# The expert stage of a small transformer layer: rounding on ScalarE, two PSUM bank pairs, a later residual sum

**Trace summary.** One profiled execution on the slowest core, in us unless ns is written; L12 is line 12 of the kernel. 1 busy time (PEld: TensorE's weight loads), 2 busy tenths in 40 slices (PEclk: granted clock), 3 DMA queues, 4 the chain that ended last, 5 costly groups with the idle time before them and its releaser, 6 DMA issues.

```text
span 293.2 us, 6016 instructions
## 1 busy us (share of the span) xinstructions
PE 262.8 (90%) x1920; PEld 236.6 (81%) x1920; DVE 234.9 (80%) x500; ACT 164.0 (56%) x305; POOL 115.7 (39%) x148
## 2 busy tenths in 40 slices
PE   0399899999999999999999859989898989898995
PEld 0187888989889898898997739979797979797994
DVE  3457677788877978788768875999999999999974
ACT  4147574985767758767595423545554636464520
POOL 5804042343351533615022333754545455454400
PEclk9999999999999999999999986999999999999999
DMA  4682712102021020110010128327373829252000
GB/s 124 197 321 72 273 55 40 37 11 66 1 38 36 2 74 0 38 36 0 0 38 0 36 82 331 109 93 235 143 248 129 280 97 293 83 179 73 1 36 36
DMA packets 11218, 28.89 MB, mean 99 GB/s; under 512 B 1376, under 2 KB 5984, under 8 KB 11200
## 3 DMA queue, kind: packets, MB, share of 16 engines
q1 hardware_dynamic: 10432, 26.44, 25.9%
q0 software_dynamic: 768, 2.23, 3.8%
HBM read 24.47 MB, written 4.19 MB: 98 GB/s over the span
## 4 chain that ended last, share of the span: by engine, by line
PE 67%; DVE 13%; issue 10%; ACT 4%; POOL 3%; DMA 1%; DVEq 0%; ACTq 0%; POOLq 0%
PE bank L1014 16%; PE bank L1015 15%; PE bank L1016 15%; DVE e_lo L960 4%; PE bank L1060 4%; PE bank L1276 3%; PE bank L1277 3%; PE bank L1107 3%; PE bank L1087 2%; DVE o_hi L986 2%; PE bank L1279 2%; PE bank L1207 2%; DVE og L983 2%; DVE v_sb L969 2%; PE bank L1138 1%
## 5 line engine op out<-in xcount | busy, mean ns | idle before, releaser
L491 POOL TENSOR_TENSOR e_lo<-raw,e_hi 128x512 fp32r<-128x512 f32 (+1 forms) x42 | 51.9, 1242 | 50.3 <-ACT e_hi L502 50.2
L1014 PE MATMUL bank<-x_hi,e_hi 128*128 (+1 forms) x176 | 51.6, 293 | 1.7 <-DVE x_lo L952 1.7
L502 ACT ACTIVATE e_hi<-raw 128x512 fp32r<-128x512 f32 (+2 forms) x96 | 45.3, 500 | 9.9 <-PE bank L1279 8.3
L1015 PE MATMUL bank<-x_lo,e_hi 128*128 (+1 forms) x176 | 50.6, 287 | 0.0
L1016 PE MATMUL bank<-x_hi,e_lo 128*128 (+1 forms) x176 | 50.5, 287 | 0.0
L664 ACT ACTIVATE am<-bank 128x256 f32<-128x256 f32 (+1 forms) x48 | 18.4, 384 | 48.2 <-PE bank L1016 48.2
L1014 PEld LDWEIGHTS bank<-x_hi,e_hi 128*128 128x128 f32 x176 | 34.6, 197 | 3.0 <-DVE x_lo L952 2.1
L1276 PE MATMUL bank<-e_hi,o_hi 128*128 128x256 f32 x96 | 28.9, 301 | 7.5 <-DVE v_sb L969 7.2
L1015 PEld LDWEIGHTS bank<-x_lo,e_hi 128*128 128x128 f32 x176 | 34.7, 197 | 0.0
L1016 PEld LDWEIGHTS bank<-x_hi,e_lo 128*128 128x128 f32 x176 | 34.6, 196 | 0.0
L986 DVE CAST o_hi<-og 128x256 fp32r<-128x256 f32 (+1 forms) x48 | 28.9, 602 | 1.6
(11 more groups left out here) (118 smaller groups left out, 670.7 us busy)
## 6 DMA issues: line engine op xcount, KB each, us to landing
raw<-w SPq DMA_DIRECT2D x16, 768.0 KB, 5.3
raw<-w SPq DMA_DIRECT2D x8, 640.0 KB, 5.1
scratch<-Hres SPq DMA_DIRECT2D x8, 256.0 KB, 2.2
sg<-scratch SPq DMA_DIRECT2D x8, 256.0 KB, 5.2
out<-v_sb SPq DMA_DIRECT2D x8, 256.0 KB, 4.9
raw<-w_attn SPq DMA_DIRECT2D x1, 1024.0 KB, 5.5
raw<-w_attn SPq DMA_DIRECT2D x1, 528.0 KB, 3.7
raw<-w_o SPq DMA_DIRECT2D x1, 512.0 KB, 4.0
```

The source lines that it names most:

```text
L491: nc.gpsimd.tensor_tensor(e_lo[:, a:a + n], raw[1 - s][:, a:a + n], e_hi[:, a:a + n].bitcast(f32), ALU.subtract).then_inc(w13_lo_done, 1)
L502: return nc.scalar.activation(dst, src, ACT.Copy)
L1014: mm(out, wh, xh, start=k == 0, stop=False)
L1015: mm(out, wh, xl, start=False, stop=False)
```

**Old kernel.**

- median of the timed runs: 295.93 us
- span of the profiled execution: 293.2 us
- TensorE busy: 262.8 us (90%), 1920 matmuls
- VectorE busy: 234.9 us (80%), 500 instructions
- ScalarE busy: 164.0 us (56%), 305 instructions
- GpSimd busy: 115.7 us (39%), 148 instructions
- the cast of VectorE (L986), 48 of them: 28.9 us, 602 ns in the mean

**Task.**

```python
x = inputs.reshape(B, E, C, D)          # E = 8 experts, D = 256
gate = jnp.einsum("becd,edf->becf", x, w1)   # F = 704
up = jnp.einsum("becd,edf->becf", x, w3)
h = jax.nn.silu(gate) * up
out = jnp.einsum("becf,efd->becd", h, w2)
```

**Patch.** ScalarE rounds the product to its high half (in the place of the cast of VectorE), after its weight copy of the same chunk. The sums of even and odd experts go to different pairs of PSUM banks, so that `down` of chunk 0 waits for the residual sum of the expert before the last. The residual sum moves from the start of the second chunk to the end of the third. VectorE's subtraction for w2 moves between its product and its low half, and one chunk later.

```diff
--- before.py
+++ after.py
@@ -154,7 +154,7 @@
         lora_ps = wo_ps = bank[7]
         g_ps = [bank[7], bank[6]]
         gu_ps = [bank[0], bank[1], bank[2]]
-        y_ps = [bank[3], bank[4]]
+        y_ps = [[bank[3], bank[4]], [bank[5], bank[6]]]
 
 
         ids_in, ids_done, consts, lr_in, wa_in, wa_rest_in, wo_in, gn_in = map(
@@ -664,6 +664,9 @@
                     nc.scalar.activation(s_act[0:r, w:w + ET], gu_ps[c % 3][0:r, 0:ET], ACT.Silu).then_inc(act_done, 1)
                     if after:
                         w13_high(e, s, c)
+                    act.wait_ge(mul_done, n + 1)
+                    need(act, down_done, n - 2)
+                    copy(h_hi[0:r, w:w + ET], h32[0:r, w:w + ET]).then_inc(hhi_done, 1)
                     if c >= 2 and after:
                         w2_high(e, s, c - 2)
                     if c < 2 and before:
@@ -966,7 +969,7 @@
                 dve.wait_ge(res_in[s], slot_count(e, s))
                 dve.wait_ge(stored[s], slot_count(e, s))
                 for t in range(2):
-                    last = nc.vector.tensor_tensor(y_out[:, s, t * D:(t + 1) * D], y_ps[t][:, 0:D],
+                    last = nc.vector.tensor_tensor(y_out[:, s, t * D:(t + 1) * D], y_ps[s][t][:, 0:D],
                                                    h_res[:, s, t * D:(t + 1) * D], ALU.add)
                 last.then_inc(y_done, 1)
 
@@ -975,24 +978,21 @@
                     n = e * FC + c
                     r = rows2(c)
                     w = c % 3 * ET
-                    if c == 1 and before:
-                        result(e - 1, 1 - s)
                     dve.wait_ge(act_done, n + 1)
                     need(dve, hlo_done, n - 2)
                     up = gu_ps[c % 3][:, ET:2 * ET] if r == P else gu_ps[c % 3][FT:2 * FT, 0:ET]
                     nc.vector.tensor_tensor(h32[0:r, w:w + ET], s_act[0:r, w:w + ET], up, ALU.mult).then_inc(mul_done, 1)
-                    dve.wait_ge(mul_done, n + 1)
-                    need(dve, down_done, n - 2)
-                    nc.vector.tensor_copy(h_hi[0:r, w:w + ET], h32[0:r, w:w + ET]).then_inc(hhi_done, 1)
+                    if c >= 3 and after:
+                        w2_low(e, s, c - 3)
+                    if c < 3 and before:
+                        w2_low(e - 1, 1 - s, FC - 3 + c)
                     dve.wait_ge(hhi_done, n + 1)
 
                     low = h_lo[:, w:w + ET] if r == P else h_hi[FT:2 * FT, w:w + ET]
                     nc.vector.tensor_tensor(low, h32[0:r, w:w + ET],
                                             h_hi[0:r, w:w + ET].bitcast(f32), ALU.subtract).then_inc(hlo_done, 1)
-                    if c >= 2 and after:
-                        w2_low(e, s, c - 2)
-                    if c < 2 and before:
-                        w2_low(e - 1, 1 - s, FC - 2 + c)
+                    if c == 2 and before:
+                        result(e - 1, 1 - s)
 
             expert(0, 0, before=False)
             expert(1, 1)
@@ -1261,17 +1261,17 @@
                                     [(e_hi[:, o:o + P], e_lo[:, o:o + P]) for o in at], xs)
                 last.then_inc(up_done, 1)
 
-            def down(e, c):
+            def down(e, s, c):
                 n = e * FC + c
                 r = rows2(c)
                 a, _ = chunk2(c)
                 pe.wait_ge(hlo_done, n + 1)
                 pe.wait_ge(w2_lo_done, n + 1)
                 if c == 0:
-                    need(pe, y_done, e)
+                    need(pe, y_done, e - 1)
                 for t in range(2):
                     w = c % 3 * ET + t * P
-                    h, y = slice(w, w + P), y_ps[t][:, 0:D]
+                    h, y = slice(w, w + P), y_ps[s][t][:, 0:D]
 
                     mm(y, h_hi[:, h], e_hi[:, a:a + D], start=c == 0, stop=False)
                     last = mm(y, h_hi[0:r, h], e_lo[0:r, a:a + D], start=False, stop=c == FC - 1)
@@ -1283,17 +1283,17 @@
                 for c in range(FC):
                     up(e, c)
                     if c >= 2:
-                        down(e, c - 2)
+                        down(e, s, c - 2)
                     elif before:
-                        down(e - 1, FC - 2 + c)
+                        down(e - 1, 1 - s, FC - 2 + c)
 
             expert(0, 0, before=False)
             expert(1, 1)
             with pe.Fori(1, E // 2) as pair:
                 for s in range(2):
                     expert(pair * 2 + s, s)
-            down(E - 1, FC - 2)
-            down(E - 1, FC - 1)
+            down(E - 1, 1, FC - 2)
+            down(E - 1, 1, FC - 1)
 
 
 def kernel(x, L0_tok_base_weight, L0_tok_lora_A, L0_tok_lora_B, L0_attn_Wq, L0_attn_Wk, L0_attn_Wv,
```

**After the run.** The kernel now needs 3.5% less time.

The changed kernel takes 285.77 us in the median of four runs (285.55 to 286.60), against 295.88 us for the kernel before it on the same chip: a ratio of 0.9651, with a 95% interval of 0.9631 to 0.9672. That is 10.1 us less; the forecast was 7.9 us less.

A forecast was written before the change was run, and what follows sets the result against it. The prediction took VectorE to set the pace in the expert loop, with TensorE waiting once per expert on shared PSUM banks. Its sum was 295.93 - 8.2 (hole) + 0.3 (tail) = 288.0 us, range 286.0 to 290.5 us.

The forecast's parts named there:

- the term of the hole: Expert loop, before each expert's first down product: TensorE's stop of 1.36 us goes, 6 x 1.36 = 8.2 us saved.
- With the second bank pair the first down product asks only for a sum one expert older, so the hole closes: Start of each expert's down products: separate PSUM banks end TensorE's wait for the previous expert's residual sum, saving 8.2 us.
- ScalarE has room for the copies: ScalarE in the expert loop: six added copies of 0.42 us make 9.9 us per expert, still below TensorE.
- the way to the other side: Expert chunks: ScalarE gives its rounded half late, 0.22 us in each of 48, + 10.6 us, 298.3 us; chance of slower 0.05.
- The path from an up product to its low half: Each chunk: silu, weight copy, rounding, subtraction take an estimated 2 us, hidden by about 3 us of products between.
- the slow steps around the 64-row products: Last chunk of each expert: starts stay 0.31 us apart instead of 0.12, about 0.9 us per expert.
- the cast's 3.6 us: VectorE in each expert: losing its cast, 602 ns in the mean, takes some 3.6 us off its 13.7 us.
- The tail: End of the kernel: rounding on another engine adds perhaps 0.3 us, uncovered.

**Why the kernel is faster, and where the prediction failed.**

The prediction missed its range by 0.2 us on the low side (285.77 us against 286.0 to 290.5 us). It also gave a wrong cause to the hole, TensorE's stop of 1.36 us before the first down product of each of six experts: it put the hole down to the shared PSUM banks, and it was VectorE's load. That error did not show in the time only because the change holds both parts, the second bank pair and the rounding moved to ScalarE. The time came out low because the term of the hole was too small and because of some smaller terms below.

- The main cause of the gain is that VectorE no longer rounds the product. With the rounding moved to ScalarE and nothing else changed the kernel took 286.24 us, against 285.77 us for the whole change and 295.9 us before; the intervals of the two ratios, 0.9678 and 0.9651, overlap, so the other parts of the change made a difference of 0.5 us that is not clear of noise. VectorE's work fell from 27.49 of 28.50 us in two experts to 19.30 of 25.52 us, it reached the residual sum 0.60 us behind the start of the last down product instead of 2.32 us, and the hole closed with one bank pair still in place. Part of VectorE's load was time lost beside GpSimd's subtractions (some 4 us of 13.7 us per expert, an estimate worked out in the last section); whether relieving GpSimd would have closed the hole too was not tried.
- "With the second bank pair the first down product asks only for a sum one expert older, so the hole closes": this step failed. With the second pair alone the ratio was 0.993, some 2 us instead of the 8.2 us of this step, and TensorE waited for VectorE's low halves instead of for the sum, with VectorE still 96% busy. The prediction had written down that VectorE sets the pace, and then priced the wait as if it belonged to the banks. Nor did it ask why the sum came late: VectorE started it 2.32 us after the last product it needed had started, which a timeline of VectorE would have shown.
- That ScalarE has room for the copies was right: the copy took 418 ns in the mean against the 420 ns assumed, ScalarE was busy 18.52 of 25.52 us, and TensorE has no listed wait in the loop, so the way to the other side that the prediction had feared, each rounded half 0.22 us late for TensorE, did not come about. The path from an up product to its low half took 2.6 to 3.1 us in the middle of the loop, not the 2 us set down for it, but the products between left 3.4 to 4.7 us and not about 3 us, so it stayed hidden. That the slow steps around the 64-row products would stay was right too; they cost 0.77 us per expert, where about 0.9 us had been read.
- That the cast's 3.6 us would come off VectorE in each expert was wrong for the whole change. VectorE's busy time fell by 15.8 us in the span, not by the 28.9 us of the casts, as its two subtractions became longer (o_lo from 694 to 913 ns, e_lo from 555 to 672 ns in the mean). With the rounding moved alone it fell by 29.4 us. This cost nothing, since TensorE is now the limit.
- The term of the hole was mis-sized: 6 x 1.36 = 8.2 us forecast, 85.50 - 76.56 = 8.94 us measured over the same six experts. Per expert that is 0.13 us more: the hole was taken up to the restart alone, and the slower steps at and after it (0.20 us between the first two down products, and 0.18 us between the first two of the fifth chunk, where 0.12 us is usual) were left out; both are gone in the changed kernel.
- The tail grew by 0.13 us where 0.3 us had been set down: from the last chunk's hand-over TensorE's final gap went from 0.54 to 0.67 us. The start of the experts and expert 0 gave 0.29 + 0.27 us that the sum did not hold; the code ahead of the experts is the same, and among the kernels profiled here their start lies between 176.08 and 176.92 us, so this is not put down to the change. The rest, some 0.7 us, is mainly that the profiled execution of before was shorter than the median one (span 293.2 us; the thirteen runs of before beside the experiments have a median span of 293.9 us). So the spans differ by 9.4 us and the medians by 10.1 us.

The Trainium skill, page "Perfetto Trace Analysis", section "Optimizing Scalar/DVE Operations", says that work which either engine can do may be worth moving to ScalarE where VectorE is saturated. The traces here agree: the copy on ScalarE is no faster than the cast without a disturbance (418 ns in the mean against 293 to 296 ns), and moving it alone was worth 9.7 us.

**What to carry to other kernels.**

When one engine waits for another, look at what the second did in the time before it answered: if it worked without a pause, the wait may belong to its load, and then another buffer only moves the wait to its next hand-over, as it did here. Take work off the full engine first, and price the gain by the period of the engine that limits next, here TensorE's 12.76 us per expert. An extra buffer pays where an order is changed so that it is needed: with the sum moved and the second bank pair missing, the kernel took 323.7 us.

**What the runs showed of the hardware.**

VectorE's subtractions and casts of 128x256 were slow only beside a subtraction of GpSimd, and its product with one operand in PSUM never was. In the kernel before, the cast ran from 293 to 1041 ns and the subtractions up to 1404 ns; every cast over 296 ns and every subtraction over 428 ns shared time with a subtraction of GpSimd. The product stayed between 403 and 423 ns in all 48 instances, about half of which did so too. In the changed kernel GpSimd's subtraction and VectorE's run side by side like this (timelines of GpSimd and of VectorE):

```profile
231.74 1.29 POOL L491 TENSOR_TENSOR e_lo<-raw,e_hi 128x512 fp32r<-128x512 f32 x1 [0.48 <-ACT e_hi L502]
```

```profile
231.47 0.41 DVE L984 TENSOR_TENSOR og<-am,bank 128x256 f32<-128x256 f32 x1
231.80 1.52 DVE L963 TENSOR_TENSOR e_lo<-raw,e_hi 128x256 fp32r<-128x256 f32 x1
233.25 0.41 DVE L992 TENSOR_TENSOR o_lo<-og,o_hi 128x256 fp32r<-128x256 f32 x1
```

GpSimd starts at 231.74 us and ends at 233.03 us; VectorE's subtraction, issued 0.06 us behind it, ends at 233.32 us, about 0.3 us later, and the next one takes 0.41 us again. So it seems to have waited out GpSimd's instruction before it could finish. The Trainium skill, page "SBUF — State Buffer", section "Who interferes with whom", says that a VectorE instruction with two SBUF inputs contends with a GpSimd instruction that reads SBUF, and that one with at most one SBUF input outside the two-port modes does not; the 1.52 us and the 403 to 423 ns agree with it. The cast, which reads one operand in SBUF, was held up as well; whether it ran in one of those modes no run here shows.

How much time a moved instruction takes off VectorE therefore depends on what then stands beside GpSimd. The means of the instructions of 128x256 in ns, and an estimate of what they lost in all, against 293 ns for the cast and 425 and 415 ns for the two subtractions undisturbed:

| | cast, x40 | o_lo, x40 | e_lo, x35 | lost, estimate |
|---|---|---|---|---|
| before | 665 | 694 | 584 | 31.6 us |
| rounding moved to ScalarE alone | none | 818 | 415 | 15.7 us |
| the changed kernel | none | 913 | 724 | 30.3 us |

Before, that is some 4 us in each of eight experts. With the rounding moved alone, VectorE's busy time fell by 29.4 us, as much as the casts had taken. In the changed kernel, where the subtraction for w2 and the sum stand elsewhere, the two subtractions lost nearly as much to GpSimd as all three instructions before, and the busy time fell by 15.8 us.

TensorE's clock kept its full level, 1.00, over holes of 1.36 us once in each expert; in the changed kernel with one bank pair, where six holes lasted 3.6 us, it was granted 0.50 behind them, the level of 1.2 GHz. One such expert took 230.19 - 212.29 = 17.90 us, 5.1 us more than 12.76 us, and the six took 17.75 to 18.95 us, so a hole cost 5.0 to 6.2 us and not 3.6 us.
